# Sines and cosines of the carry pre-pass: one quarter computed, three rotated, and fewer weight conversions inside the projection loop

## The chip, the cores and the metric

The kernel runs on the 8 cores of one Trainium2 chip. Each core works on its own half of one of four sequences, with no traffic between cores. The metric is the time of one execution on the device, in microseconds (us), taken from the slowest core.

## The reference, cut to what matters

The layer adds three things to its input: an attention-like branch with a running sum over positions, a five-matrix feed-forward branch, and the input itself. What the change touches is the running sum:

```python
magnitude = jax.nn.sigmoid(jnp.einsum('bsd,ed->bse', x, W_mag) + b_mag) * 5.0
phi = random_phases[None, None, :] * position * 0.01
cos_phi = jnp.cos(phi)
sin_phi = jnp.sin(phi)
weighted = magnitude * x
mem_r = jnp.cumsum(weighted * cos_phi, axis=1)
mem_i = jnp.cumsum(weighted * sin_phi, axis=1)
acc_mag = jnp.cumsum(magnitude, axis=1)
```

x is (4, 4096, 1024) and is normalized first. Behind it come layer norm over 4096 concatenated features, W1 with gelu, W2, and the other branch: `silu(w1 x) * (w2 x)`, then h1 and h2 (4096 x 4096, both with gelu), then w3. The result is the sum of both branches and x.

## The kernel before

A core holds 2048 tokens, in NP = 4 parts of M = 512 tokens; features lie on the 128 partitions, in 8 blocks of 128. A core that has the second half of a sequence needs the three sums (real, imaginary, magnitude) over the first half. Every core computes these sums, and a mask clears them where they are not wanted. So the program has a prelude before its four main parts:

1. Statistics of the normalization for all chunks of 128 tokens, own half and previous half (`stats_chunk`, L372), then the normalized previous half is written to `big1` (`emit_prev_xnb`).
2. For each part `pp` of the previous half the projection by W_mag (`emit_wmag_prev`, L577): 8 output blocks, each 8 matmuls of 128x512 (L505), with sigmoid on ScalarE (L581) into `big2`. That makes 32 blocks, here called m0 to m31. Their weights (256 KB in bf16 each) come through the POOL DMA queue into two halves of `wstage`; the load of block m waits until the matmuls of block m-2 are done.
3. Between these weight loads the POOL queue issues copies that convert h1 from f32 to bf16, from DRAM to DRAM (`h1b<-h_t`, 32 copies of 1 MB in bf16, called converts here). `_wmag_hook` puts one convert behind every second load; what is left of the 32 is issued in one go behind the last load (L678), and here this is called the flush.
4. `emit_A0(0)` normalizes the first own part, and `emit_lite(pp)` (L596) makes the sums, here called lite. It goes through the 8 feature blocks in pairs: `seg_a` of the even one, `seg_a` of the odd one, then `seg_b` of both. `seg_a` forms the phase from a row of positions (`pos_p`, one SP DMA for each part into the same buffer), reduces it to one period in nine VectorE operations, and has ScalarE take sine and cosine (`emit_sincos`, L424). `seg_b` multiplies by sigmoid, x, cosine and sine and sums along the tokens.
5. `emit_A1(0)` (L695): 8 blocks by W_mag and 8 by W_q on the first own part, from four weight loads of 1 MB (2 x `wmag_t`, 2 x `wq_t`), on POOL behind the flush. Its sigmoid on ScalarE (L722) is queued behind all that lite puts on ScalarE, and writes over the parts of `big2` from which lite's parts 0 and 1 read. TensorE holds three output banks, so it can run three blocks before the first of these evacuations.
6. Behind the last `wq_t` load, POOL issues the 32 converts of h2 (L930), and behind those the first weights of W1.
7. `emit_mid(0)` (L729) makes the running sums of the first own part on VectorE, and needs ScalarE for logarithm, exponential and sine; `emit_ln2` and `emit_a3b_block` are the second layer norm. Only when its last block is normalized (L923) does TensorE start on W1 (`stream_projection`, L505).

From there on the four main parts run one after another, and TensorE sets the pace for most of it.

Each engine takes its instructions in the order of the program. A wait is a semaphore count on the engine's own instruction stream, and everything behind a waiting instruction waits with it. The order on POOL around the change is this:

```python
    for pp in range(NP):
        emit_wmag_prev(pp, hook=_wmag_hook)
    while _h1ch:
        _h1ch.pop(0)()
    B_CVH1.w = {"CVT": cnt["CVT"]}
    emit_A0(0)
    for pp in range(NP):
        emit_lite(pp)
...
    emit_A1(0)
    emit_convert(dr["h2b"], dr["h2_t"], DH, 0, 32, B_CVH2, "CV2")
    for _s in emit_mid(0, alt=True):
```

Of the kernel before, what the change touches and what calls it, by code (L numbers as in the profile page):

```python
# [18 lines left out]
PI_F = float(np.float32(np.pi))  # L19
# [5 lines left out]
CW1 = float(_c1)  # L25
# [31 lines left out]
def build_program(cfg: CFG):  # L57
# [183 lines left out]
    def a1b(q):  # L241
        return (q % 2) * 32 * M
# [350 lines left out]
    def tlbB(i):  # L593
        return B1REG[32 + i]

    def emit_lite(pp):  # L596
        uq = pp // 2
        base = sigp_base(pp)
        dop("sync", "LDP", xo[:, POS:POS + M],
            ap3(dr["pos_p"], pp * M, [[T, 128], [1, M]]), writes=[B_POS])  # L600

        def seg_a(b, sq, tf, tfb):
            V(lambda e, b=b, sq=sq: e.tensor_scalar(
                out=sf(sq, 2), in0=xo[:, POS:POS + M],
                scalar1=vec["v_rp"][:, b:b + 1],
                scalar2=0.01, op0=ALU.mult, op1=ALU.mult),
              reads=[B_POS, B_VEC["v_rp"]], writes=sfb(sq, 2))
            emit_sincos(sq, 2, 3, 4, 5, 0, 1, tf=tf, tfb=tfb)

        def seg_b(b, sq, tf, tfb):  # L610
            gsl = slice(base + b * M, base + (b + 1) * M)
            sreg = b2r_abs(gsl.start, gsl.stop)
            xnpb = xnp_blk(pp, b)
            xnp = big1[:, xnpb:xnpb + M]
            xnp_buf = mov_xnp_bufs_fn(pp)(b)
            V(lambda e, gsl=gsl, xnp=xnp: e.tensor_tensor(
                out=tf(2), in0=big2[:, gsl], in1=xnp, op=ALU.mult),
              reads=sreg + xnp_buf, writes=[tfb(2)])
            V(lambda e: e.tensor_tensor(
                out=tf(3), in0=tf(2), in1=tf(1), op=ALU.mult),  # L620
              reads=[tfb(2), tfb(1)], writes=[tfb(3)])
            V(lambda e, sq=sq: e.tensor_scalar(
                out=tf(4), in0=tf(3), scalar1=1.0, scalar2=None,
                op0=ALU.mult, op1=ALU.add, accum_out=sf(sq, 3, 1)),
              reads=[tfb(3)], writes=[tfb(4)] + sfb(sq, 3))
            V(lambda e, b=b, sq=sq: e.tensor_tensor(
                out=carries[:, b:b + 1], in0=carries[:, b:b + 1],
                in1=sf(sq, 3, 1), op=ALU.add),
              reads=sfb(sq, 3) + [B_CR], writes=[B_CR])
            V(lambda e: e.tensor_tensor(  # L630
                out=tf(3), in0=tf(2), in1=tf(0), op=ALU.mult),
              reads=[tfb(2), tfb(0)], writes=[tfb(3)])
            V(lambda e, sq=sq: e.tensor_scalar(
                out=tf(4), in0=tf(3), scalar1=1.0, scalar2=None,
                op0=ALU.mult, op1=ALU.add, accum_out=sf(sq, 3, 1)),
              reads=[tfb(3)], writes=[tfb(4)] + sfb(sq, 3))
# [12 lines left out]

        for bp in range(4):  # L650
            seg_a(2 * bp, uq, tl, tlb)
            seg_a(2 * bp + 1, 1 - uq, tlB, tlbB)
            seg_b(2 * bp, uq, tl, tlb)
            seg_b(2 * bp + 1, 1 - uq, tlB, tlbB)

    def emit_A0(pm):
        pbase = pm * M
# [13 lines left out]

    def _wmag_hook():
        _wg[0] += 1
        if _wg[0] % 2 == 0 and _h1ch:
            _h1ch.pop(0)()
    for pp in range(NP):
        emit_wmag_prev(pp, hook=_wmag_hook)
# [561 lines left out]
```

How the kernel before makes its waits and increments, by code:

```python
def build_program(cfg: CFG):  # L57
# [149 lines left out]
        def cl(e, fn=fn, waits=waits, sem=sem):  # L207
            for s, v in waits:
                e.wait_ge(sems[s], v)
            fn(e).then_inc(sems[sem], 1)
# [12 lines left out]
        def cl(e, out_ap=out_ap, in_ap=in_ap, waits=waits, sem=sem):  # L223
            for s, v in waits:
                e.wait_ge(sems[s], v)
            e.dma_start(out=out_ap, in_=in_ap).then_inc(sems[sem], 16)
# [886 lines left out]
                    in0=uf(q, 8, XC),  # L1113
                    in1=obuf[:, b * M + c * XC:b * M + (c + 1) * XC], op=ALU.add),
                  reads=[ubuf(q, 8)] + oreg, writes=ob_bufs(buf))
            gc = (pbase + c * XC) // XC
            dop("sync", f"STS{buf}",
                ap3(dr["y_fm"], gc * (128 * 8 * XC), [[8 * XC, 128], [1, 8 * XC]]),
                ap3(big2f, ob_f(buf), [[32 * M, 128], [1, 8 * XC]]),
                reads=ob_bufs(buf))
    t0_, t1_ = cnt["STS0"], cnt["STS1"]
    q_["sync"].append(lambda e: e.wait_ge(sems["STS0"], t0_))
    q_["sync"].append(lambda e: e.wait_ge(sems["STS1"], t1_))
    block = es.enter_context(nc.Block())
```

## Time and profile before

| | us |
|---|---|
| median of 2 runs | 5042.46 |
| the two runs | 5096.01 and 4988.91 |
| the profiled execution | 4983.59 |
| its span on core 2, the slowest | 4982.0 |
| spans of the other cores | 4960.1 to 4974.8 |

The times are those of the slowest core. The profiled execution lies 1.6 us above its span. The page gives TensorE 71% of the span, VectorE 32%, ScalarE 19% and GpSimd 8%; these are averages over stages with different limits. The prelude (up to the first matmul of W1) is the first quarter of the span, and TensorE is mostly idle in it. In the rows below, PE is TensorE, PEld its weight loads, DVE is VectorE, ACT is ScalarE, POOL is GpSimd and SPq is the DMA queue of SyncE. "L505" is line 505 of the kernel. A timeline row has start, duration, engine, line, operation, destination and source, count, and in brackets the idle time of the engine just before it with what ended it.

### The profile page before, as it was taken

To read this page: it belongs to the slowest core of one execution; us is meant where nothing else is said; L and a number is where in the kernel's file an instruction comes from. 1 tells how busy PE (TensorE), PEld (TensorE's weight loads), DVE (VectorE), ACT (ScalarE), POOL (GpSimd) and SP (SyncE) were. 2 spreads that over 40 slices of the span, in tenths; PEclk is the share of its full clock that TensorE was granted. 3 is DMA by queue.
4 is the path that set the end of the run, shared out by engine and by line. 5 is a ranking of instruction groups with operands and counts; after the bars stand their busy time and mean duration, and the time that the engine had idled before them with its cause. 6 is when DMAs were issued, how large, how long until landed. Compare 5 with 4: busy or idle time off the path is not lost.

```text
span 4982.0 us, 46203 instructions; the slowest of 8 cores (4960.1 to 4982.0 us)
## 1 busy us (share of the span) xinstructions
PE 3551.4 (71%) x15210; PEld 1545.9 (31%) x15504; DVE 1616.9 (32%) x3773; ACT 924.5 (19%) x1243; POOL 399.8 (8%) x756
## 2 busy tenths in 40 slices
PE   3334000133887999877789997887999878899994
PEld 2211000001333444233334442332444333344441
DVE  2342588763013441250234404203443051100003
ACT  1110111220012331201133311011332200110000
POOL 0001000100020000001200000011000000210000
PEclk9986555656998999789999997998999889999997
DMA  3259950998685444366844443767444356844443
GB/s 82 72 116 140 112 61 13 118 110 111 117 127 123 147 152 152 76 128 119 135 133 153 148 149 68 142 114 121 152 149 152 102 105 136 125 143 152 152 135 80
DMA packets 125700, 600.89 MB, mean 121 GB/s; under 512 B 15867, under 2 KB 15900, under 8 KB 78364
## 3 DMA queue, kind: packets, MB, share of 16 engines
q0 software_dynamic: 108288, 545.31, 52.2%
q1 hardware_dynamic: 17180, 52.60, 3.3%
q8 instruction: 132, 2.16, 0.2%
q14 instruction: 100, 0.82, 0.1%
HBM read 866.29 MB, written 75.50 MB: 189 GB/s over the span
## 4 chain that ended last, share of the span: by engine, by line
PE 56%; DMA 20%; DVE 13%; issue 7%; ACT 1%; DVEq 1%; SPq 0%; POOLq 0%; ACTq 0%
PE ps L505 45%; DMA wstage<-w_t 9%; DMA wstage<-fw_t 5%; PE ps L998 2%; PE ps L989 2%; PE ps L716 2%; PE ps L895 1%; DMA xo<-x_fm 1%; PE ps L885 1%; DVE xo L473 1%; DMA wstage<-wmag_t 1%; DMA xo<-xp_fm 1%; DMA wstage<-h2b 1%; DMA wstage<-wq_t 1%; DMA xo<-pos_p 1%
## 5 line engine op out<-in xcount | busy, mean ns | idle before, releaser
L505 PE MATMUL ps<-big,wstage 128*128 128x512 bf16 x11790 | 2705.1, 389 | 440.9 <-DMA wstage<-w_t 156.6
L505 PEld LDWEIGHTS ps<-big,wstage 128*128 128x128 bf16 x12032 | 1190.1, 100 | 1959.7 <-issue 652.6
L716 PE MATMUL ps<-xn_hi,wstage 128*128 128x512 bf16 x504 | 122.7, 404 | 440.5 <-ACT big L722 176.6
L1008 DVE SCALAR_TENSOR_TENSOR big<-ps,svv_s,big 128x512 bf16<-128x512 f32 x128 | 96.1, 751 | 961.3 <-PE ps L998 961.3
L998 PE MATMUL ps<-xn_hi,wstage 128*128 128x512 bf16 x1002 | 242.2, 382 | 34.9 <-DMA wstage<-fw_t 29.3
L989 PE MATMUL ps<-xn_hi,wstage 128*128 128x512 bf16 x1002 | 239.9, 379 | 30.9 <-DMA wstage<-fw_t 25.2
L328 DVE COPY big<-ps 33x128 f32<-33x128 f32 (+1 forms) x36 | 11.8, 327 | 628.0 <-PE ps L895 526.2
L716 PEld LDWEIGHTS ps<-xn_hi,wstage 128*128 128x128 bf16 x512 | 51.8, 103 | 511.4 <-issue 460.4
L1050 ACT ACTIVATE big<-ps,svv_h2s 128x512 bf16<-128x512 f32 x128 | 87.9, 687 | 627.9 <-PE ps L505 627.6
L1072 DVE SCALAR_TENSOR_TENSOR obuf<-ps,svv_s,obuf 128x512 f32<-128x512 f32 x32 | 24.0, 750 | 554.6 <-PE ps L505 554.4
L895 PE MATMUL ps<-big,sel_b_sb 128*33 128x512 bf16 x128 | 73.5, 574 | 172.3 <-ACT big L891 142.8
L226 POOL DMA_DIRECT2D wstage<-w_t x128 | 67.7, 529 | 1439.6 <-PE ps L505 1309.4
L1034 ACT ACTIVATE big<-ps,svv_h1s 128x512 bf16<-128x512 f32 x128 | 87.9, 687 | 471.3 <-PE ps L505 470.7
L226 POOL DMA_DIRECT2D wstage<-fw_t x256 | 135.3, 528 | 404.1 <-PE ps L998 156.6
L1003 ACT ACTIVATE big<-ps,svv_s 128x512 f32<-128x512 f32 x128 | 87.9, 687 | 420.0 <-PE ps L989 420.0
L998 PEld LDWEIGHTS ps<-xn_hi,wstage 128*128 128x128 bf16 x1024 | 96.1, 98 | 169.8 <-issue 67.7
L396 PE MATMUL ps<-big,sel_a_sb 128*33 128x128 bf16 x256 | 32.4, 307 | 161.4 <-ACT big L388 108.1
L989 PEld LDWEIGHTS ps<-xn_hi,wstage 128*128 128x128 bf16 x1024 | 95.0, 97 | 165.3 <-issue 62.9
L784 DVE TENSOR_TENSOR big<-big 128x512 f32<-128x512 f32 x32 | 22.1, 690 | 366.7 <-ACT big L768 366.7
L949 ACT ACTIVATE big<-ps,svv_b 128x512 bf16<-128x512 f32 x64 | 44.0, 687 | 493.4 <-PE ps L505 493.3
L226 POOL DMA_DIRECT2D wstage<-h1b x128 | 67.8, 530 | 834.1 <-PE ps L505 757.0
L226 POOL DMA_DIRECT2D wstage<-h2b x128 | 67.7, 529 | 831.7 <-PE ps L505 780.7
(135 smaller groups left out, 2509.1 us busy)
## 6 DMA issues: line engine op xcount, KB each, us to landing
wstage<-h1b POOLq DMA_DIRECT2D x128, 1024.0 KB, 5.1
wstage<-h2b POOLq DMA_DIRECT2D x128, 1024.0 KB, 5.1
wstage<-w_t POOLq DMA_DIRECT2D x96, 1024.0 KB, 8.9
wstage<-fw_t POOLq DMA_DIRECT2D x256, 256.0 KB, 5.0
h1b<-h_t POOLq DMA_DIRECT2D x32, 1024.0 KB, 22.4
h2b<-h_t POOLq DMA_DIRECT2D x32, 1024.0 KB, 157.8
xo<-x_fm SPq DMA_DIRECT2D x48, 512.0 KB, 4.7
xo<-xp_fm SPq DMA_DIRECT2D x32, 512.0 KB, 3.5
```

The costliest lines, as they stand in the source:

```text
L226: e.dma_start(out=out_ap, in_=in_ap).then_inc(sems[sem], 16)
L473: V(lambda e, b=b, buf=buf, c=c: e.tensor_tensor(out=xst_blk(buf, b, XC), in0=xst_blk(buf, b, XC), in1=mu_ap_fn(c), op=ALU.subtract), read ...
L505: last = e.matmul(psum[bank][:, 0:NMOV], wt_ap, mov_fn(k), start=(k == 0), stop=(k == K - 1))
L716: last = e.matmul(psum[bank][:, 0:NMOV], wt_ap, mov_xn(k), start=(k == 0), stop=(k == KD - 1))
L885: TE(lambda e, gsb=gsb, first=first: e.matmul(psum[3][0:33, 0:NMOV], sel_a[:], big1[:, gsb:gsb + M], start=first, stop=False), reads=breg ...
L895: TE(lambda e, slot=slot, last=last, q=q: e.matmul(psum[3][0:33, 0:NMOV], sel_b[:], big2[:, sq_off(q, slot):sq_off(q, slot) + NMOV], start ...
L989: last = e.matmul(psum[bankA][:, 0:NMOV], wt_ap, mov_xn(k), start=(k == 0), stop=(k == KD - 1))
L998: last = e.matmul(psum[bankB][:, 0:NMOV], wt_ap, mov_xn(k), start=(k == 0), stop=(k == KD - 1))
L1003: S(lambda e, m=m, bankA=bankA, ctxb=ctxb: e.activation(out=big1f[:, (ctxb // 2):(ctxb // 2) + M], in_=psum[bankA][:, 0:NMOV], func=AF.Sil ...
L1008: V(lambda e, m=m, bankB=bankB, yb=yb, ctxb=ctxb: e.scalar_tensor_tensor(out=big2[:, yb + m * M:yb + (m + 1) * M], in0=psum[bankB][:, 0:NM ...
L1034: S(lambda e, m=m, bank=bank, ctxb=ctxb: e.activation(out=big1[:, ctxb + m * M:ctxb + (m + 1) * M], in_=psum[bank][:, 0:NMOV], func=AF.Gel ...
L1050: S(lambda e, m=m, bank=bank, yb=yb: e.activation(out=big2[:, yb + m * M:yb + (m + 1) * M], in_=psum[bank][:, 0:NMOV], func=AF.Gelu, scale ...
```

## The change

The phase of part `pp` is that of part 0 plus a constant for each feature, 0.01 x 512 x pp x random phase. The change uses this:

- `emit_rot_scalars` is new. It computes sine and cosine of these constants for parts 1 to 3, on tiles of 128 x 8: three rounds of ten VectorE operations and two ScalarE sines. Within a round the reduction is that of `emit_sincos`. It stands between `emit_A0(0)` and the first `emit_lite`. A round writes a buffer from which the sine of the round before reads.
- In part 0 `seg_a` is as before, but sine and cosine go to 16 blocks of `big1` (`sc_store`), where they are kept.
- In parts 1 to 3 `seg_a` has four VectorE operations on 128 x 512 in bf16, two TENSOR_SCALAR and two SCALAR_TENSOR_TENSOR, and nothing on ScalarE. The `pos_p` loads of these parts are still issued, but nothing reads them.
- The odd blocks of a pair have their temporaries in the first blocks of `big1`, since the old place is taken by `sc_store`.
- `_wmag_hook` puts a convert behind every third weight load instead of every second one: 10 in the loop instead of 16, and 22 at once behind the last load instead of 16. The first convert, which was issued at the very start of the program behind the first two loads (neither waits), now stands behind the third, which waits for the first matmuls.

```diff
+    def tlB0(i, n=M):
+        return big1[:, i * M:i * M + n]
...
+    def sc_store(b, j, n=M):
+        base = a1b(1) + (2 * b + j) * M
+        return big1[:, base:base + n]
...
+    def emit_rot_scalars():
...
+        for jx in range(3):
+            V(lambda e, jx=jx: e.tensor_scalar(
+                out=s8(2), in0=vec["v_rp"][:], scalar1=0.01 * M * (jx + 1),
+                scalar2=None, op0=ALU.mult),
+              reads=[B_VEC["v_rp"]], writes=s8b(2))
+            V(lambda e: e.tensor_scalar(out=s8(3), in0=s8(2), scalar1=INV2PI,
+                                        scalar2=0.5, op0=ALU.mult, op1=ALU.add),
+              reads=s8b(2), writes=s8b(3))
...
+            S(lambda e, jx=jx: e.activation(
+                out=scf[:, 24 + 8 * jx:24 + 8 * jx + 8], in_=s8(3),
+                func=AF.Sin),
+              reads=s8b(3), writes=[B_SCF])
...
+            S(lambda e, jx=jx: e.activation(
+                out=scf[:, 8 * jx:8 * jx + 8], in_=s8(4), func=AF.Sin,
+                bias=epsc[:, 1:2], scale=1.0),
+              reads=s8b(4) + [B_EPS], writes=[B_SCF])
...
     def emit_lite(pp):
         uq = pp // 2
         base = sigp_base(pp)
         dop("sync", "LDP", xo[:, POS:POS + M],
             ap3(dr["pos_p"], pp * M, [[T, 128], [1, M]]), writes=[B_POS])
 
-        def seg_a(b, sq, tf, tfb):
-            V(lambda e, b=b, sq=sq: e.tensor_scalar(
-                out=sf(sq, 2), in0=xo[:, POS:POS + M],
-                scalar1=vec["v_rp"][:, b:b + 1],
-                scalar2=0.01, op0=ALU.mult, op1=ALU.mult),
-              reads=[B_POS, B_VEC["v_rp"]], writes=sfb(sq, 2))
-            emit_sincos(sq, 2, 3, 4, 5, 0, 1, tf=tf, tfb=tfb)
-
-        def seg_b(b, sq, tf, tfb):
+        def chain(b):
+            if b % 2 == 0:
+                return uq, tl, tlb
+            return 1 - uq, tlB0, tlbB0
+
+        def seg_a(b):
+            sq, tf, tfb = chain(b)
+            if pp == 0:
+                V(lambda e, b=b, sq=sq: e.tensor_scalar(
+                    out=sf(sq, 2), in0=xo[:, POS:POS + M],
+                    scalar1=vec["v_rp"][:, b:b + 1],
+                    scalar2=0.01, op0=ALU.mult, op1=ALU.mult),
+                  reads=[B_POS, B_VEC["v_rp"]], writes=sfb(sq, 2))
+                emit_sincos(sq, 2, 3, 4, 5, 0, 1,
+                            tf=lambda i, b=b: sc_store(b, i),
+                            tfb=lambda i, b=b: sc_store_b(b, i))
+            else:
+                jx = pp - 1
+                cc = scf[:, 8 * jx + b:8 * jx + b + 1]
+                sc = scf[:, 24 + 8 * jx + b:24 + 8 * jx + b + 1]
+                V(lambda e, b=b, cc=cc: e.tensor_scalar(
+                    out=tf(4), in0=sc_store(b, 0), scalar1=cc, scalar2=None,
+                    op0=ALU.mult),
+                  reads=[sc_store_b(b, 0), B_SCF], writes=[tfb(4)])
+                V(lambda e, b=b, sc=sc: e.scalar_tensor_tensor(
+                    out=tf(0), in0=sc_store(b, 1), scalar=sc, in1=tf(4),
+                    op0=ALU.mult, op1=ALU.add),
+                  reads=[sc_store_b(b, 1), B_SCF, tfb(4)], writes=[tfb(0)])
+                V(lambda e, b=b, sc=sc: e.tensor_scalar(
+                    out=tf(4), in0=sc_store(b, 0), scalar1=sc, scalar2=None,
+                    op0=ALU.mult),
+                  reads=[sc_store_b(b, 0), B_SCF, tfb(4)], writes=[tfb(4)])
+                V(lambda e, b=b, cc=cc: e.scalar_tensor_tensor(
+                    out=tf(1), in0=sc_store(b, 1), scalar=cc, in1=tf(4),
+                    op0=ALU.mult, op1=ALU.subtract),
+                  reads=[sc_store_b(b, 1), B_SCF, tfb(4)], writes=[tfb(1)])
+
+        def seg_b(b):
+            sq, tf, tfb = chain(b)
+            if pp == 0:
+                sin_ap, sin_b = sc_store(b, 0), sc_store_b(b, 0)
+                cos_ap, cos_b = sc_store(b, 1), sc_store_b(b, 1)
+            else:
+                sin_ap, sin_b = tf(0), tfb(0)
+                cos_ap, cos_b = tf(1), tfb(1)
...
-            V(lambda e: e.tensor_tensor(
-                out=tf(3), in0=tf(2), in1=tf(1), op=ALU.mult),
-              reads=[tfb(2), tfb(1)], writes=[tfb(3)])
+            V(lambda e, cos_ap=cos_ap: e.tensor_tensor(
+                out=tf(3), in0=tf(2), in1=cos_ap, op=ALU.mult),
+              reads=[tfb(2), cos_b], writes=[tfb(3)])
...
         for bp in range(4):
-            seg_a(2 * bp, uq, tl, tlb)
-            seg_a(2 * bp + 1, 1 - uq, tlB, tlbB)
-            seg_b(2 * bp, uq, tl, tlb)
-            seg_b(2 * bp + 1, 1 - uq, tlB, tlbB)
+            seg_a(2 * bp)
+            seg_a(2 * bp + 1)
+            seg_b(2 * bp)
+            seg_b(2 * bp + 1)
...
     def _wmag_hook():
         _wg[0] += 1
-        if _wg[0] % 2 == 0 and _h1ch:
+        if _wg[0] % 3 == 0 and _h1ch:
...
     emit_A0(0)
+    emit_rot_scalars()
     for pp in range(NP):
         emit_lite(pp)
```

## Rows read from the trace of the kernel before

**Rows 1.** Busy us by stretch: PE, PEld, DVE, ACT, POOL; PEclk, DMA share, GB/s.
```profile
500.00:690.00 190.00, 15.09 (x48) 5.42 (x47) 124.75 (x307) 24.61 (x36) 10.89 (x21) 0.54 0.98 113
690.00:860.00 170.00, 0.03 (x1) 0.00 (x0) 140.67 (x348) 21.01 (x31) 0.00 (x0) 0.51 0.01 3
895.00:1200.00 305.00, 39.54 (x68) 7.33 (x68) 197.01 (x390) 64.79 (x93) 0.89 (x2) 0.51 0.99 112
1166.00:1186.00 20.00, 0.00 (x0) 0.00 (x0) 0.00 (x0) 0.00 (x0) 0.00 (x0) 0.50 0.93 105
```

**Rows 2.** Timeline around the start of W1, POOL, DVE and PE.
```profile
878.05 0.74 POOL L226 DMA_DIRECT2D wstage<-wq_t  x1 [6.53 <-PE ps L716]
878.78 16.02 POOL L226 DMA_DIRECT2D h2b<-h_t  x32
...
1164.06 0.41 DVE L923 TENSOR_SCALAR big<-big,svv_lng,svv_lnb 128x512 bf16<-128x512 bf16 x1
...
1201.66 15.58 PE L505 MATMUL ps<-big,wstage 128*128 128x512 bf16 x62 [97.32 <-issue]
```

**Rows 3.** DMA issues, 895 to 1200: count, KB each, us to landing.
```profile
wstage<-w_t POOLq DMA_DIRECT2D x2, 1024.0 KB, 305.4
```

**Rows 4.** Timeline of PE, A1's first blocks.
```profile
682.94 7.09 PE L716 MATMUL ps<-xn_hi,wstage 128*128 128x512 bf16 x24 [168.37 <-DVE big L446]
...
866.66 10.84 PE L716 MATMUL ps<-xn_hi,wstage 128*128 128x512 bf16 x39 [176.63 <-ACT big L722]
```

**Rows 5.** Timeline of DVE in lite, and its first wait in mid.
```profile
518.00 0.42 DVE L619 TENSOR_TENSOR invt<-invt 128x512 bf16<-128x512 bf16 x1 [79.85 <-ACT invt L459]
...
613.00 0.48 DVE L603 TENSOR_SCALAR big<-xo,svv_rp 128x512 f32<-128x512 f32 x1 [21.62 <-DMA xo<-pos_p]
...
634.87 0.48 DVE L603 TENSOR_SCALAR big<-xo,svv_rp 128x512 f32<-128x512 f32 x1
...
641.11 0.48 DVE L603 TENSOR_SCALAR big<-xo,svv_rp 128x512 f32<-128x512 f32 x1
...
656.38 0.48 DVE L603 TENSOR_SCALAR big<-xo,svv_rp 128x512 f32<-128x512 f32 x1
...
872.87 0.16 DVE L645 TENSOR_TENSOR carries<-carries,big 128x1 f32<-128x1 f32 x1
...
897.68 0.69 DVE L784 TENSOR_TENSOR big<-big 128x512 f32<-128x512 f32 x1 [8.17 <-ACT big L768]
```

**Rows 6.** Groups by line and shape, DVE: count, busy, mean ns, idle.
```profile
L923 DVE TENSOR_SCALAR big<-big,svv_lng,svv_lnb 128x512 bf16<-128x512 bf16 x32 | 13.2, 412 | 3.8 <-DVE big L919 0.5
...
L435 DVE SCALAR_TENSOR_TENSOR big<-big 128x512 f32<-128x512 f32 x24 | 16.6, 692 | 2.5
...
L630 DVE TENSOR_TENSOR invt<-invt 128x512 bf16<-128x512 bf16 x12 | 5.0, 418 | 0.0
```

**Rows 7.** Timeline of the projection loop over the previous half, POOL and PE.
```profile
314.08 0.51 POOL L226 DMA_DIRECT2D h1b<-h_t  x1
...
330.25 5.92 PE L505 MATMUL ps<-big,wstage 128*128 128x512 bf16 x16 [9.47 <-DMA wstage<-wmag_t]
...
446.94 5.60 PE L505 MATMUL ps<-big,wstage 128*128 128x512 bf16 x16 [7.44 <-DMA wstage<-wmag_t]
...
451.05 0.55 POOL L226 DMA_DIRECT2D wstage<-wmag_t  x1 [9.98 <-PE ps L505]
...
504.12 8.27 POOL L226 DMA_DIRECT2D h1b<-h_t  x17
...
509.53 5.03 PE L505 MATMUL ps<-big,wstage 128*128 128x512 bf16 x15 [6.48 <-DMA wstage<-wmag_t]
```

**Rows 8.** Timeline of the first 23 us, SP and POOL.
```profile
2.73 0.52 POOL L226 DMA_DIRECT2D h1b<-h_t  x1
...
8.18 5.19 SPq L226 DMA_DIRECT2D mask_sb<-mask  x1
...
17.75 0.35 SPq L226 DMA_DIRECT2D sel_a_sb<-sel_a  x1
```

More of the change, by code:

```diff
@@ L101, in build_program @@
     vec = {nm: sbt("sv" + nm, [128, w], F32) for nm, w in VEC_SHAPES}
+    scf = sbt("scf", [128, 48], F32)
     mask_sb = sbt("mask_sb", [128, 1], F32)
@@ L170, in build_program @@
     B_MASK, B_EPS = Buf("mask"), Buf("eps")
+    B_SCF = Buf("scf")
     B_CVH1 = Buf("cvh1")
@@ L594, in tlbB, with tlbB0, sc_store_b, s8 @@
         return B1REG[32 + i]
+    def tlB0(i, n=M):
+        return big1[:, i * M:i * M + n]
+    def tlbB0(i):
+        return B1REG[i]
+    def sc_store(b, j, n=M):
+        base = a1b(1) + (2 * b + j) * M
+        return big1[:, base:base + n]
+    def sc_store_b(b, j):
+        return B1REG[32 + 2 * b + j]
+    def emit_rot_scalars():
+        def s8(i):
+            return sf(0, i, 8)
+        def s8b(i):
+            return sfb(0, i)
+        def s8i(i):
+            return si32(0, i, 8)
+        for jx in range(3):
[6 more added lines that the diff above has]
+              reads=s8b(2), writes=s8b(3))
+            V(lambda e: e.tensor_copy(out=s8i(5), in_=s8(3)),
+              reads=s8b(3), writes=s8b(5))
+            V(lambda e: e.tensor_copy(out=s8(3), in_=s8i(5)),
+              reads=s8b(5), writes=s8b(3))
+            V(lambda e: e.scalar_tensor_tensor(out=s8(5), in0=s8(3),
+                                               scalar=-CW1, in1=s8(2),
+                                               op0=ALU.mult, op1=ALU.add),
+              reads=s8b(3) + s8b(2), writes=s8b(5))
+            V(lambda e: e.scalar_tensor_tensor(out=s8(4), in0=s8(3),
+                                               scalar=-CW2, in1=s8(5),
+                                               op0=ALU.mult, op1=ALU.add),
+              reads=s8b(3) + s8b(5), writes=s8b(4))
+            V(lambda e: e.tensor_scalar(out=s8(5), in0=s8(4), scalar1=-PI_F,
+                                        scalar2=None, op0=ALU.is_lt),
+              reads=s8b(4), writes=s8b(5))
+            V(lambda e: e.scalar_tensor_tensor(out=s8(3), in0=s8(5),
+                                               scalar=TWO_PI_F, in1=s8(4),
+                                               op0=ALU.mult, op1=ALU.add),
+              reads=s8b(5) + s8b(4), writes=s8b(3))
+            S(lambda e, jx=jx: e.activation(
+                out=scf[:, 24 + 8 * jx:24 + 8 * jx + 8], in_=s8(3),
+                func=AF.Sin),
+              reads=s8b(3), writes=[B_SCF])
+            V(lambda e: e.tensor_scalar(out=s8(5), in0=s8(3), scalar1=PI_F / 2,
+                                        scalar2=None, op0=ALU.is_gt),
+              reads=s8b(3), writes=s8b(5))
+            V(lambda e: e.scalar_tensor_tensor(out=s8(4), in0=s8(5),
+                                               scalar=-TWO_PI_F, in1=s8(3),
+                                               op0=ALU.mult, op1=ALU.add),
+              reads=s8b(5) + s8b(3), writes=s8b(4))
+            S(lambda e, jx=jx: e.activation(
+                out=scf[:, 8 * jx:8 * jx + 8], in_=s8(4), func=AF.Sin,
+                bias=epsc[:, 1:2], scale=1.0),
+              reads=s8b(4) + [B_EPS], writes=[B_SCF])
@@ new lines, in seg_a @@
+        def seg_a(b):
[19 more added lines that the diff above has]
+                    out=tf(0), in0=sc_store(b, 1), scalar=sc, in1=tf(4),
+                    op0=ALU.mult, op1=ALU.add),
+                  reads=[sc_store_b(b, 1), B_SCF, tfb(4)], writes=[tfb(0)])
[7 more added lines that the diff above has]
+                  reads=[sc_store_b(b, 1), B_SCF, tfb(4)], writes=[tfb(1)])
@@ L629, in seg_b @@
               reads=sfb(sq, 3) + [B_CR], writes=[B_CR])
-            V(lambda e: e.tensor_tensor(
-                out=tf(3), in0=tf(2), in1=tf(0), op=ALU.mult),
-              reads=[tfb(2), tfb(0)], writes=[tfb(3)])
+            V(lambda e, sin_ap=sin_ap: e.tensor_tensor(
+                out=tf(3), in0=tf(2), in1=sin_ap, op=ALU.mult),
+              reads=[tfb(2), sin_b], writes=[tfb(3)])
             V(lambda e, sq=sq: e.tensor_scalar(
```

## The prediction

> **What bounds the kernel now.** All numbers are of core 2, the slowest. I read the page first: TensorE is nearly idle in the first quarter of the span. So I read the busy time by stretch there [rows 1]. The DMA engines are full from 500 to 690 (share 0.98, 113 GB/s) and from 895 to 1200 (0.99, 112 GB/s), and empty from 690 to 860 (0.01), where only DVE works: 140.7 of 170 us. The reader is to see two full stretches of DMA with a hole between them, and lite on DVE in the hole.
>
> Next, what ends the prelude. In the timeline DVE's last normalization starts at 1164.06, yet PE begins W1 only at 1201.66, and the row names no releaser [rows 2]. The DMA issues do: the first two W1 loads took 305.4 us to land [rows 3], since they lie behind the 32 converts of h2, issued at 878.78 [rows 2]. So W1 waits for this DMA chain, and DVE is 37 us ahead of it. The chain is as late as the second `wq_t` load, issued at 878.05 [rows 2], behind which the converts of h2 stand on POOL. That load waits for A1's matmuls, and these stood still: PE ran three blocks at 682.94 and sat 176.6 us until ACT had evacuated a bank at 866.66 [rows 4]. ACT was not busy. Its queue held lite's sines of parts 1 to 3, each of which waits for DVE. So lite holds up DVE's own path and, through ACT, the DMA path. The question is how far each comes forward, and whether the DMA engines have room.
>
> Two prices from this. A convert costs 9.4 us of full DMA engines (1.049 MB at 112 GB/s [rows 1]). From the second `wq_t` load to W1 it is 1201.66 - 878.05 = 323.6 us [rows 2], with a load at either end and the 32 converts between; nothing in the change touches this piece.
>
> **The DMA chain, part by part.**
>
> *Start.* The first convert was issued at 2.73; then two small SP loads that otherwise issue in 0.35 us took until 17.75 from 8.18 [rows 8]. Without the convert there, these two give back 17.75 - 8.18 - 0.7 = 8.9 us, and the statistics behind them start that much earlier. I take 8.7; the bounds are 0 and 9.
>
> *Loop.* Before, the queue was always full: five pairs of blocks from 446.94 to 509.53, 12.5 us each [rows 7], that is one convert (9.4) and two loads (1.55 each). With one convert in three blocks a full queue would need 9.4 + 4.7 = 14.1 us. But only two loads can stand behind a convert, and the next convert stands behind the third load, which waits for a matmul that needs the first of these two. So the queue runs empty each time. That price is seen once: the convert issued at 314.08 into a nearly empty queue let PE go on at 330.25, 16.2 us later; then 4.1 us from a block's start to the next load (446.94 to 451.05) and 0.5 for the issue [rows 7]: 20.8, with a load of x in it. I take 20, nearer to this row, since the new loop has just this order; bounds 14.1 and 22. The ten converts have nine periods: 180 us. The first is issued one block earlier than the row at 314.08 shows, and to stay simple I keep that time less the start: 305.4. The last two blocks start at 305.4 + 180 + 16.2 = 501.6, against 509.53. The loop is thus no faster; it is 8 us early by the start alone.
>
> *Flush.* 17 converts (that of the hook and 16 more) were issued together at 504.12 [rows 7], and from 509.53 to A1's first matmul at 682.94 it took 173.4 us [rows 4]. Now there are 22: 5 x 9.4 = 47 more, 220.4. A1 starts at 722.0, 39 later than before. This is what the hook takes away. The Trainium skill (DMA: Bandwidth & Descriptors, section Anatomy of one DMA — SWDGE (gpsimd) path) has a fit of 2.0 us plus bytes over 436 GB/s for a DMA of this queue, as an estimate 4.4 us for 1 MB. By it the five converts would cost 22, and the result below would be 25 us earlier. The rows disagree, with 9.4 for this copy that casts from DRAM to DRAM, and the measurement decides.
>
> *A1.* In parts 1 to 3 ACT has nothing any more, so the evacuations run as soon as blocks are done. What they overwrite is read for the last time in lite's part 1, which ends near 669 (below). 24 matmuls took 7.09 us [rows 4], 2.4 a block. Four blocks need 9.5; the second weight load lands 9.4 after the first; four more blocks 9.5. The second `wq_t` load is issued at 722.0 + 19 = 741, against 878.05: 137 earlier. W1 could start at 1201.66 - 137 = 1065.
>
> **DVE's path.** Before, DVE came back to lite at 518.00 after waiting 79.9 us for ACT, and finished at 873.03: 355.0 us [rows 5]. Four terms change it.
> - A seg_a took 641.11 - 634.87 = 6.24 us, a pair with both seg_b 21.51 [rows 5]. The new one has four operations in a row. For TENSOR_SCALAR in bf16 the row is 0.41 [rows 6]. For SCALAR_TENSOR_TENSOR all in bf16 there is no row: f32 takes 0.69, and a two-input product in bf16 0.42 [rows 6]. I take 0.69, the same operation. With 0.1 between dependent ones that is 2.4; bounds 1.9 and 3.2 (all four at 0.69). 24 x (6.24 - 2.4) = 92 saved.
> - The wait of 21.6 us for part 1's positions [rows 5] is gone, since nothing reads them. The load of mid's positions stands behind three such loads on SP. Each such load is issued when the old positions were last read; the stalled one landed some 21.6 + 15.3 = 37 us after that (the wait, and the two seg_b ahead of it, 21.51 - 6.24). From 600, when part 0 is done, four of them take until 748, before mid needs them.
> - The rotation scalars stand ahead of lite on DVE. Round 2 waits for the sine of round 1, which on ACT is behind the loop's last sigmoid. So two rounds, 20 operations, run after that point. The nearest row is 0.16 for 128 x 1 [rows 5], with its gap 0.27: 5.3 us; bounds 3 and 16.
> - The first pair's two seg_a used to run in that wait and now stand behind it: 2 x 6.24 = 12.5.
>
> Lite now takes 355.0 - 92 - 21.6 + 5.3 + 12.5 = 259, from 510 (8 early): it ends at 769, 104 early. Part 1 ends at 510 + 18 + 4 x 21.5 + 4 x 13.8 = 669. From lite's end to the last normalization it was 1164.5 - 873.0 = 291.4. The 8.2 us in which mid waited for ACT behind A1 [rows 5] go, since A1 is through by 741 + 9.4 + 9.5 = 760: 283. DVE is done at 1052, 13 ahead of the DMA chain, so the DMA chain sets W1's start at 1065.
>
> **The sum.** 4983.59 (the profiled execution, 1.6 above its span) - 137 = 4847. The shown median, 5042.46, is of two runs, 4988.91 and 5096.01; the profiled one stands 5 below the first. I forecast an execution like these two, and put it at 4850. Nothing after W1's start is touched.
>
> **Rivals.**
> - *The loop fills its queue* (14.1 a period). Then it ends 53 us earlier, and DVE with it: W1 at 1012, 4794. For it: the queue was always full before. Against it: the third load's wait. Chance 0.12.
> - *The hook costs more.* Periods of 22 and no gain at the start: the last blocks at 314.1 + 198 + 16.2 = 528, W1 at 1091. DVE, with its operations at the dear end too (3.2 a seg_a: 19; scalars: 11), 1052 + 27 + 30 = 1109: 4891. Chance 0.12; a third of it lies above the 2% line.
> - *A1 still waits for lite,* through the blocks that its evacuations overwrite. Then the second `wq_t` load comes at lite's end + 5 = 774, as before [rows 2, 5], and W1 at 774 + 323.6 = 1098: 4880. For it: 176.6 us of such a wait [rows 4]. Against it: ACT's order was the cause, and part 1 ends 50 us before. Chance 0.05.
> - *What is won is given back behind W1's start.* 3780 us follow; 1% there is 38 us, which leaves 99 of 137, and 3.6% leaves nothing: 4885 to 4985. Nothing in the rows points to it, chance 0.05.
> - *Slower: converts run slower beside DVE.* 54 converts (22 and 32) now run almost wholly beside DVE. If each took 137 / 54 = 2.5 us more (11.9 instead of 9.4), nothing would be left; at 13.8 the kernel would be 100 us slower, 5085. Against it: 112 GB/s with DVE busy 197 of 305 us, and 105 with DVE idle from 1166 to 1186 [rows 1]. Chance 0.03. The Trainium skill (SBUF — State Buffer, section SBUF: two separate sides) speaks for it: while DVE runs an operation that uses both ports, GpSimd can't write the descriptors of POOL's DMAs. The trace does not bear that out here: the 32 converts were issued in 16.02 us, 0.5 each, with DVE at work [rows 2].
>
> **How the numbers follow.** My own case has 0.63, 4825 to 4875. The range takes in the full queue and the dear hook, from 4794 to 4896 (4891 and the 5 us above). About 2% (100 us) is what a measurement of this kernel can tell from no change. Faster by more than that: 0.63 + 0.12 + 0.08 + 0.03 of the third = 0.86; within 2%: 0.11; slower: 0.03.
>
> **What the changed kernel's profile would show.** Lite: seg_a of parts 1 to 3 at 2.4 us, no wait for positions, end near 769. The loop's last blocks near 502, with DMA gaps of some 5 us in each period. A1's first matmul near 722, and no wait of PE for ACT there. The hole in the DMA share shrinks from 170 us to some 20. The second `wq_t` load near 741, W1 near 1065, DVE's last normalization shortly before. It would be wrong if A1 still waits for ACT, if the 22 converts end much later than 715, or if DVE's last normalization comes after the W1 loads land.

## The result, and the profile after

The changed kernel is faster: the ratio of its time to that of the kernel before is 0.9647, with a 95% interval of 0.9628 to 0.9667. The profiled execution took 4823.24 us against 4983.59, which is 160 less; its slowest core is now core 7 with a span of 4821.6, and core 2 has 4795.5. The forecast was 4850, from a sum with a gain of 137. The time lies 1.8 below the prediction's own case (4825 to 4875) and inside its whole range (4794 to 4896). The sign and the two paths came out as predicted; one term of the sum, the period of the loop, was too large, and so the gain came out larger. Executions of either kernel in which four or all cores had a lower granted clock, and took some per cent longer, are left out, and of `start_conv`, which has no others, only cores 0 to 3 are used.

The rows below are of core 2, as in [rows 1 to 8]. Lines have moved: L505 is now L507, L716 is L820, L923 is L1027. First the busy time by stretch of the changed kernel (PE, PEld, DVE, ACT, POOL; then PEclk, DMA share, GB/s):

```profile
500.00:690.00 190.00, 0.00 (x0) 0.00 (x0) 158.34 (x419) 10.28 (x16) 0.00 (x0) 0.50 1.00 115
690.00:860.00 170.00, 34.12 (x127) 13.96 (x129) 146.28 (x325) 40.67 (x56) 18.47 (x36) 0.58 0.94 115
895.00:1047.00 152.00, 39.02 (x67) 7.27 (x67) 80.77 (x163) 27.34 (x42) 0.00 (x0) 0.50 0.98 114
```

The hole in the DMA share from 690 to 860, 0.01 in [rows 1], is filled: 0.94. Next the timeline of the changed kernel, PE, POOL and DVE, in order of time:

```profile
466.17 0.51 POOL L228 DMA_DIRECT2D h1b<-h_t  x1
...
472.44 10.76 POOL L228 DMA_DIRECT2D h1b<-h_t  x22
...
480.88 4.42 PE L507 MATMUL ps<-big,wstage 128*128 128x512 bf16 x10 [9.50 <-DMA wstage<-wmag_t]
...
489.18 0.17 DVE L625 TENSOR_SCALAR big<-big 128x8 f32<-128x8 f32 x1 [75.82 <-ACT scf L647]
...
494.24 0.48 DVE L677 TENSOR_SCALAR big<-xo,svv_rp 128x512 f32<-128x512 f32 x1
...
705.20 16.72 PE L820 MATMUL ps<-xn_hi,wstage 128*128 128x512 bf16 x63 [218.43 <-DMA wstage<-wmag_t]
...
722.47 0.74 POOL L228 DMA_DIRECT2D wstage<-wq_t  x1 [6.17 <-PE ps L820]
723.20 15.90 POOL L228 DMA_DIRECT2D h2b<-h_t  x32
...
747.20 0.16 DVE L748 TENSOR_TENSOR carries<-carries,big 128x1 f32<-128x1 f32 x1
...
1025.99 0.41 DVE L1027 TENSOR_SCALAR big<-big,svv_lng,svv_lnb 128x512 bf16<-128x512 bf16 x1
1047.94 15.84 PE L507 MATMUL ps<-big,wstage 128*128 128x512 bf16 x62 [81.30 <-issue]
```

A1's matmuls run in one go at 705.20, where [rows 4] had a stop of 176.6 us for ScalarE. The second `wq_t` load goes out at 722.47 instead of 878.05, and W1 starts at 1047.94 instead of 1201.66 [rows 2]. VectorE is done at 1026.4, 21.5 ahead of W1. The row of W1 names no releaser; the DMA issues do, as in [rows 3] (735 to 745):

```profile
wstage<-w_t POOLq DMA_DIRECT2D x2, 1024.0 KB, 305.6
```

The first of these two loads is issued at 738.74, behind the converts of h2, and so lands near 1044: the weights are still the later of the two.

Over all eight cores W1 starts at 1204.3 before and 1042.0 after (means), 162.3 earlier. From W1's start to the end of the span it is 3763.8 before and 3766.7 after. So the gain lies wholly ahead of W1 and is kept.

### The profile page after: what moved, and what is told of

The parts are those of the page before. It is cut to its first block, busy times and chain, and to the rows that moved or that the text cites. A ratio compares the mean times of both kernels' runs of the same rounds, so it can differ in the third digit from the quotient of the medians.

```text
span 4821.6 us, 46111 instructions; the slowest of 8 cores (4795.5 to 4821.6 us)
## 1 busy us (share of the span) xinstructions
PE 3570.2 (74%) x15504; PEld 1547.0 (32%) x15504; DVE 1545.3 (32%) x3659; ACT 896.5 (19%) x1201; POOL 399.7 (8%) x756
## 4 chain that ended last, share of the span: by engine, by line
PE 58%; DMA 20%; DVE 13%; issue 7%; ACT 1%; DVEq 1%; SPq 0%; POOLq 0%; ACTq 0%; POOL 0%
PE ps L507 47%; DMA wstage<-w_t 9%; DMA wstage<-fw_t 5%; PE ps L1093 2%; PE ps L1102 2%; PE ps L999 1%; PE ps L820 1%; PE ps L989 1%; DVE xo L475 1%; DMA xo<-x_fm 1%; DMA wstage<-wmag_t 1%; DMA xo<-xp_fm 1%; PE ps L398 1%; PE ps L333 1%; ACT big L390 1%
## 5 line engine op out<-in xcount | busy, mean ns | idle before, releaser
L507 PE MATMUL ps<-big,wstage 128*128 128x512 bf16 x12032 | 2721.8, 389 | 384.0 <-DMA wstage<-w_t 157.1
L507 PEld LDWEIGHTS ps<-big,wstage 128*128 128x128 bf16 x12032 | 1189.8, 100 | 1919.6 <-issue 595.5
L820 PE MATMUL ps<-xn_hi,wstage 128*128 128x512 bf16 x512 | 122.4, 403 | 320.0 <-DMA wstage<-wmag_t 222.5
L820 PEld LDWEIGHTS ps<-xn_hi,wstage 128*128 128x128 bf16 x512 | 51.8, 102 | 390.6 <-issue 338.9
```

The lines of the kernel that those rows point to most:

```text
L507: last = e.matmul(psum[bank][:, 0:NMOV], wt_ap, mov_fn(k), start=(k == 0), stop=(k == K - 1))
L820: last = e.matmul(psum[bank][:, 0:NMOV], wt_ap, mov_xn(k), start=(k == 0), stop=(k == KD - 1))
```

## The experiments

The table has means over the eight cores, in us: when A1 and W1 start, and from W1's start to the end of the span ("rest"). The last column is the time of the profiled execution, set by the slowest core.

| kernel | A1's first matmul | second wq_t load | W1 | rest | profiled time |
|---|---|---|---|---|---|
| before | 683.9 | 880.5 | 1204.3 | 3763.8 | 4983.6 |
| hook_only | 691.4 | 859.8 | 1183.2 | 3761.3 | 4964.6 |
| rot_only | 690.0 | 707.0 | 1059.7 | 3769.4 | 4848.3 |
| act_gate | 703.6 | 746.0 | 1068.0 | 3764.6 | 4858.2 |
| after | 701.3 | 718.0 | 1042.0 | 3766.7 | 4823.2 |
| one_at_a_time | 696.2 | 713.1 | 1036.6 | 3767.3 | 4822.1 |
| a1_first | 427.1 | 520.2 | 959.8 | 3871.4 | 4875.1 |
| a1_stats | 433.2 | 525.3 | 965.1 | 3780.1 | 4761.9 |

**Which part of the change does what.** The first two runs take one part each.

```diff
 rot_only (changed kernel)
-        if _wg[0] % 3 == 0 and _h1ch:
+        if _wg[0] % 2 == 0 and _h1ch:
 hook_only (kernel before)
-        if _wg[0] % 2 == 0 and _h1ch:
+        if _wg[0] % 3 == 0 and _h1ch:
```

> The changed kernel with the converts of h1 behind every second weight load again (16 and a flush of 17), so the rotations alone. Theory A (two chains, the later of which sets W1): the loop is that of before, last two blocks at 512.6 (before, core 7), A1 at 684, no wait for ScalarE, second wq_t load 16.5 later at 701, W1's weights there at 701 + 323.5 = 1024. But lite starts 36 us later than in the changed kernel (476.6 there), so VectorE's last normalization moves from 1021 to 1057: W1 at 1058 against 1044, released by VectorE and not by the weights; time 14 above the changed kernel, 4837. Theory B (the prediction's: the hook costs 39 us of flush, the DMA chain alone counts): W1 at 1026, 18 below the changed kernel, 4805.

Core 7 started W1 at 1058.70 (1058 expected by theory A), and 4848.3 is 25 above the changed kernel. On core 2 the trace of `rot_only`, POOL, DVE and PE:

```profile
709.34 0.74 POOL L228 DMA_DIRECT2D wstage<-wq_t  x1 [6.37 <-PE ps L820]
...
1059.31 0.41 DVE L1027 TENSOR_SCALAR big<-big,svv_lng,svv_lnb 128x512 bf16<-128x512 bf16 x1
...
1060.24 4.95 PE L507 MATMUL ps<-big,wstage 128*128 128x512 bf16 x12 [60.32 <-DVE big L1027]
```

Here the row does name a releaser, VectorE's last normalization. The weights would have been there at 709.34 + 324 = 1033. So with the rotations alone VectorE's path is the bound; theory B falls. It bears the prediction's name, but the prediction takes the later of two paths: with the start and the loop of before, its VectorE path ends at 1052 + 8 = 1060, against 1060.24 measured.

> The kernel before with nothing but the hook of the change: a convert behind every third weight load, 10 in the loop and 22 in the flush. Theory A: the loop's last two blocks come at 477 instead of 513 and lite starts 36 us earlier; A1 at 704 still waits for ScalarE behind lite's sines, so the second wq_t load comes 36 earlier, at 845, and W1 at 1170 instead of 1206: 4984 - 36 = 4948. Theory B (the loop is 8 us earlier by the start alone, as the prediction has it): W1 at 1198, 4975. Theory C (the longer flush counts already here): A1 at 704 would be 21 later and W1 with it, 5005.

W1 came 21.1 earlier, between A's 36 and B's 8. Theory C falls: A1 came 7.5 later, yet W1 earlier. Lite did start 41 earlier (the last two blocks at 470.8 instead of 512.1, means). The waits of DVE in lite on core 2, us in total, times, longest:

```profile
DVE invt L619 <- ACT invt L459: 63.4, 1, 63.4
DVE big L603 <- DMA xo<-pos_p: 40.4, 2, 20.8
```

There are now two waits for positions, where [rows 5] had one of 21.6: lite began so early that a second of its position loads fell into the flush. 41 - 19 = 22, as measured. This also says what the rotations do beside saving operations: the changed kernel has no such wait.

The hook alone gives 21, the rotations alone 145, both 162. By the prediction's sums the hook, on top of the rotations, puts W1 from 1060 to 1065; measured, it brings W1 from 1059.7 to 1042.0.

**Was ScalarE's order the gate of A1?**

```diff
+                if pp == NP - 1 and b == 7:
+                    S(lambda e: e.activation(out=gate[:], in_=tf(1, 1),
+                                             func=AF.Identity),
+                      reads=[tfb(1)], writes=[B_GATE])
```

> The changed kernel with one small ScalarE copy (128x1) behind the last rotation of lite's part 3, so that ScalarE's queue holds something of lite again; its result is not used. Theory A (ScalarE's order was the gate of A1): PE runs three blocks of A1 at 704 and waits until the copy at about 732 (the last pair of lite starts at 728); the second wq_t load comes some 11 us later, at 744 instead of 720.5, and W1 at 1068 instead of 1044: 24 above the changed kernel, 4846. Theory G (the buffers that A1 overwrites were the gate, or the weights): no change, 4823.

PE and ScalarE in `act_gate`, core 7:

```profile
698.87 6.85 PE L826 MATMUL ps<-xn_hi,wstage 128*128 128x512 bf16 x24 [224.04 <-DVE big L699]
...
727.11 0.20 ACT L708 ACTIVATE gate<-big 128x1 f32<-128x1 bf16 x1 [165.35 <-DVE big L703]
...
729.46 10.37 PE L826 MATMUL ps<-xn_hi,wstage 128*128 128x512 bf16 x40 [23.74 <-ACT big L832]
```

Three blocks, then a wait of 23.74 for ScalarE, which itself waited for VectorE until 727.11 to make one copy of 128x1. W1 was 26 later (24 expected), and the rest unchanged. One instruction of lite on ScalarE's queue is enough, though it is only 0.20 us of work.

**Why was the loop faster than predicted?** The trace has the packets of each convert, 32 of 32 KB. Their times, added up and divided by the 16 engines, are what the convert takes of the DMA engines. On core 2 of the changed kernel that is 4.9 to 6.8 us for seven of the ten converts in the loop (8.1 to 9.0 for the other three), and 8.3 to 9.7 in the flush. Two groups of runs ask why.

```diff
 two_cores, even_cores, one_core: ids = [0, 1], [0, 2, 4, 6], [0]
-    res = run_bass_kernel_spmd(nc, in_maps, core_ids=list(range(8)))
+    res = run_bass_kernel_spmd(nc, [in_maps[i] for i in ids], core_ids=ids)
 one_at_a_time
-        _h1ch.pop(0)()
+        _h1ch.pop(0)(extra=[("CVT", cnt["CVT"])])
```

> The changed kernel on cores 0 and 1 alone; the other six cores' share of the output is not computed. Disputed: why a convert took about 5 us in the loop but 9.4 in the flush. Theory D (a bandwidth that a pair of neighbouring cores shares): with both cores of a pair at work the flush is as slow as on eight cores, 22 converts in some 205 us, A1 some 227 us behind the loop's last two blocks. Theory E (a limit of the whole chip): with 2 of 8 cores a convert takes about 5 us, and A1 comes 22 x 5 + 20 = 130 us behind the last two blocks. Theory F (converts queued behind one another in one core's queue slow each other): 227, as on eight cores.

> The changed kernel on cores 0, 2, 4 and 6 alone; the other four cores' share of the output is not computed. Theory D (shared by a pair of neighbours): no neighbour works, a convert takes about 5 us in the flush too, and A1 comes some 130 us behind the loop's last two blocks; W1 then waits for VectorE, not for its weights. Theory E (whole chip): half the traffic, also about 130. Theory F (a core's own queue): 227 us, as on eight cores. Together with the run on two neighbours this tells the three apart: D is slow there and fast here, E fast in both, F slow in both.

> The changed kernel on core 0 alone; the other cores' share of the output is not computed. It settles whether neighbours have a part in the price of a convert, since a run on fewer cores may have put them beside each other. Theory D (bandwidth shared by neighbours): a convert takes about 5 us in the flush as well, A1 comes some 130 us behind the loop's last two blocks, W1 waits for VectorE near 1021. Theory F (a core's own queue: converts standing behind one another slow each other): the flush is that of eight cores, A1 227 us behind the last two blocks, W1 at 1044.

> The changed kernel on eight cores, where each convert of the flush waits until the one before it has landed. Theory F (own queue): a convert alone takes about 5 us and 2 to 3 for the round through the wait, 22 of them some 165 instead of 205: A1 40 us earlier, at 664, the weights of W1 there at 1004, and W1 at 1022 with VectorE as the later one: 22 below the changed kernel, near 4800. Theory D (shared by neighbours): the neighbour fills each gap, a convert takes 9.4 or more, A1 comes at 704 to 760 and W1 at 1044 to 1100: 4823 to 4880.

Two cores and four cores were as slow as eight: A1 226.0 us behind the last two blocks on core 1 of the first, and 113 to 116 GB/s in the flush of both. That speaks against E: a limit of the whole chip would leave more for each of two. By its expectation `even_cores` would speak for F. But its trace numbers the cores 0 to 3, so whether they were neighbours is not shown, and the run does not tell D from F. One core alone does. The flush of `two_cores` (core 1), then that of `one_core`, busy time by stretch:

```profile
500.00:690.00 190.00, 0.00 (x0) 0.00 (x0) 158.27 (x421) 9.46 (x14) 0.00 (x0) 0.50 0.99 113
```

```profile
460.00:560.00 100.00, 0.00 (x0) 0.00 (x0) 82.61 (x211) 11.74 (x20) 0.25 (x1) 0.50 1.00 216
```

Timeline of `one_core`, PE and POOL:

```profile
448.01 10.69 POOL L228 DMA_DIRECT2D h1b<-h_t  x22
449.81 5.30 PE L507 MATMUL ps<-big,wstage 128*128 128x512 bf16 x15 [2.87 <-DMA wstage<-wmag_t]
...
567.16 16.83 PE L820 MATMUL ps<-xn_hi,wstage 128*128 128x512 bf16 x63 [112.05 <-DVE big L693]
...
995.31 4.90 PE L507 MATMUL ps<-big,wstage 128*128 128x512 bf16 x12 [60.05 <-DVE big L1027]
```

Alone, a core moves 216 GB/s where it moves 113 beside another: 1.049 MB / 216 GB/s = 4.9 us a convert, and A1 comes 117.4 us behind the last two blocks instead of 224. The whole program takes 4669.33, and from W1's start on 3672 instead of 3767, so the core gains behind W1 too. F falls, since the queue of this core is as long as before. The DMA share is full in both runs, at twice the rate in one: the engines are not the limit in the flush of eight cores. `one_at_a_time` was to tell D from F as well, and does not. POOL there, core 7, and the landing of its 22 converts (475 to 690):

```profile
494.61 0.49 POOL L228 DMA_DIRECT2D h1b<-h_t  x1 [8.59 <-DMA h1b<-h_t]
503.93 0.49 POOL L228 DMA_DIRECT2D h1b<-h_t  x1 [8.82 <-DMA h1b<-h_t]
```

```profile
h1b<-h_t POOLq DMA_DIRECT2D x22, 1024.0 KB, 8.9
```

With one convert under way at a time each takes 9.3 us, as D has it. But on a core alone too a convert in the loop needs 8.4 from issue to landing (row in the next section). F reckoned with 5 and a wait of 2 to 3; with 8.4 it comes to nearly the same as D. What the run does show is a flush no longer than before with a DMA share of only 0.71.

What is shown is a limit that two cores share: 113 GB/s of output for each of two, 226 together, and 216 for one alone. A convert reads 2.10 MB in f32 and writes 1.05 MB in bf16, so with both directions counted a core beside another has 3.15 / 9.3 = 338 GB/s and a core alone 3 x 216 = 648; with reads alone it is 226 and 432. The Trainium skill (HBM Reference, section Specifications (TRN2)) says that the two cores of a pair share the memory's bandwidth, about 358 GB/s for each when both stream and about 425 for one alone. The runs agree with the sharing; with the two figures they agree only if the first is taken for both directions and the second for reads. That the limit lies in the memory itself no run here shows.

**What the first convert at the start costs.**

```diff
-        if _wg[0] % 3 == 0 and _h1ch:
+        if (_wg[0] % 3 == 0 or _wg[0] == 2) and _h1ch:
```

> The changed kernel with one convert more at the program's start, behind the first two weight loads, as the kernel before has it; the flush has 21 instead of 22. Prediction's term: the start costs 8.7, so the first W_mag block comes at 308 instead of 300 and lite and VectorE's last normalization 8 later (1029). On the DMA chain one convert less in the flush gives back 9.4: A1 at 703, W1 at 1043. Since the weights are the later one, the time is that of the changed kernel within 2 us, 4823. Rival: both chains are 8 later, W1 at 1052, 4831.

On cores 0 to 3 the first W_mag block came at 309.8 instead of 299.5, so the start costs 10.3. One convert less in the flush gave back 8.8 (225.7 from its issue to A1 against 234.5), but the flush was issued 12.2 later, so A1 came 3.4 later, and W1 at 1050.5 against 1044.3 on the same cores: 6 later. That lies between the two expectations, nearer to the rival.

**The loads that nothing reads.**

```diff
+        if pp == 0:
+            dop("sync", "LDP", xo[:, POS:POS + M], ...
-        dop("sync", "LDP", xo[:, POS:POS + M], ...
```

> The changed kernel without the three position loads of parts 1 to 3 that nothing reads. In the changed kernel they lie in the flush, at some 37 us each from issue to landing, beside the 22 converts; so do the positions and the two x loads of the stage behind lite (512 KB each), which came after the flush before the change. Flush to A1 took 234 us there (mean of the cores), 8 more than the prediction's sum gives. Theory H (these loads take their bytes' share of the DMA engines): three loads of 256 KB less at 113 GB/s or more are up to 7 us less, so A1 comes 3 to 7 us sooner behind the flush, and W1 with it: 4816 to 4820. Theory I (VectorE's new bf16 operations slow the converts): flush to A1 stays at 234, 4823.

From the flush to A1 it took 231.6 instead of 234.0 (means of eight cores), 2.4 less, and W1 came at 1045.5 against 1042.0. The 2.4 is near the low end of H, but it did not reach W1 and is not told from the scatter between executions. How much the dead loads cost stays open; it is small.

**A better order.** With one part of the path on DMA and one on VectorE, both can be moved. `a1_first` takes the converts out of the loop, puts A1's first loads ahead of them, and 16 converts of h2 behind W1's start. `a1_stats` moves, instead of these 16, 14 converts of h1 into the statistics.

```diff
 both
-        if _wg[0] % 3 == 0 and _h1ch:
+        if False and _h1ch:
...
-    emit_convert(dr["h2b"], dr["h2_t"], DH, 0, 32, B_CVH2, "CV2")
+            if proj == 1 and between is not None:
+                between()          # in emit_A1(0): 20 converts (18 in a1_stats)
...
+    _cv(N2)                        # 28 converts (32 in a1_stats), then W1
 a1_stats, behind stats_chunk
+        if c % 2 == 1:
+            _cv(1, extra=[("VS", cnt["VS"])])
```

> The changed kernel with another order on the POOL queue: no convert in the loop; A1's two wmag_t loads straight behind the loop, then 20 converts of h1, A1's two wq_t loads, 12 of h1 and 16 of h2; the other 16 of h2 one by one behind every second W1 load and every fourth pair of loads of the two branches behind W2. Theory A (two chains): the loop's last two blocks at about 430 (VectorE normalizes x until 408), lite starts 50 us earlier than in the changed kernel and VectorE is done at 971 instead of 1021; the weights of W1 are there at 440 + 48 x 9.4 + 40 = 931, so VectorE sets W1's start at 972, 72 below the changed kernel: 4750. Rival (given back): the 16 converts behind W1's start take 9.4 each from W1's weight loads, up to 150 us: 4823 to 4900.

W1 started at 959.8, 82 earlier than after the change and released by VectorE, as theory A has it. But the rest took 3871.4 instead of 3766.7: 105 given back, 6.5 for each of the 16 converts (without cores 4 and 5, which took longest, 92 and 5.8). Its fastest execution took 4832.09 and that of the changed kernel 4808.97, so this order is no gain. PE in the first 202 us of W1 on core 2, first `a1_first` (958:1160):

```profile
L508 PE MATMUL ps<-big,wstage 128*128 128x512 bf16 x608 | 151.2, 414 | 109.9 <-DVE big L1035 59.9 <-DMA wstage<-w_t 49.9
```

In the changed kernel's first 183 us of W1 (1047:1230) the same row is

```profile
L507 PE MATMUL ps<-big,wstage 128*128 128x512 bf16 x627 | 148.1, 394 | 112.0 <-issue 81.3 <-DMA wstage<-w_t 28.8 <-ACT big L1053 1.0
```

PE waits 49.9 for weights instead of 28.8 and does fewer matmuls in a longer stretch. W1 already waits for its weights without any convert, so there is little room there.

> The order on the POOL queue of the run a1_first (no convert in the loop, A1's loads ahead of the converts), but the converts that stood behind W1's start go into the statistics stage: 14 converts of h1, one behind every second chunk of tokens, each held by POOL until VectorE is done with that chunk. The other 50 stand ahead of W1's weights. Theory A: the DMA engines have room there (share 0.23 to 0.29 in the first 300 us; two chunks take 14.9 us, a convert 9.4 at the most), so the statistics keep their pace, VectorE's last normalization is at 961 as in a1_first, the weights are there at about 957, W1 starts at 962 and nothing is given back behind it: 82 below the changed kernel, 4741. Rival: the converts hold up the loads of x, 9.4 for each in the worst case; then W1 comes up to 130 later, 4823 to 4870.

The ratio to the kernel before is 0.9485, with an interval of 0.9429 to 0.9541: faster than the changed kernel's 0.9647. Busy time by stretch of `a1_stats`, core 7:

```profile
0.00:300.00 300.00, 105.01 (x620) 81.30 (x620) 105.83 (x349) 54.05 (x95) 8.31 (x20) 1.00 0.60 123
300.00:430.00 130.00, 74.99 (x276) 27.94 (x276) 58.94 (x212) 25.66 (x38) 19.11 (x36) 0.91 0.59 111
```

The share of the first 300 us rose from 0.26 to 0.60, and the first W_mag block came at 303.0 instead of 299.4: 14 converts cost 3.6 us there. The loop, free of converts, is done at about 427. W1 starts at 965.1 (962 expected), released by VectorE, and the rest is 13 longer than after the change; why is not shown.

## Why the prediction was right, and where it was not

*What bounds it:* right. W1 waits for whichever is later, VectorE's last normalization or weights that stand behind the converts. `rot_only` shows the first case, the changed kernel the second.

*The gate of A1:* right, and shown by `act_gate`. The rival that A1 still waits for lite through the buffers fell.

*The loop:* this step failed. A period was to be 20 us and the loop "no faster". On core 2 the ten converts were issued from 304.81 to 466.17, nine periods of 17.9, and from the last to the last two blocks it took 14.7 instead of 16.2: 480.88 against 501.6, 20.7 early. The fault was to take one row, "with a load of x in it", as the price of all nine periods. Core 2 of the changed kernel, SP and POOL:

```profile
368.22 23.58 SPq L228 DMA_DIRECT2D xo<-x_fm  x4
...
404.00 0.51 POOL L228 DMA_DIRECT2D h1b<-h_t  x1
```

The first five periods, up to 404.00, took 19.8 each, as forecast. The last four took 15.5, nearer to the 14.1 of a full queue. Between the two the loads of x end: the last is issued by 391.8 and lands at 401.8. All eight cores show this step, with means of 18.6 and 15.6.

The converts became cheaper as well, in time of the DMA engines as above: 6.8 us for the one at 314.08 from which the price was read, 7.0 for the first five of the new loop (mean), 5.2 for the next four, and 4.9 to 5.1 for all of `one_core`. So a sparse convert often comes near the price of a core alone, well below the 9.4 of a full stretch. In `one_core`, where the price is the same throughout, the periods still go from 15.9 to 14.2 at this place. TensorE's mean granted clock rose on core 2 too, from 0.66 of full speed (300 to 405) to 0.79 (405 to 470). How much each is of the 4.3 us between the two kinds of period no run separates. Median landing of a convert in the loop, core 7 of the changed kernel (300 to 470), then core 0 in `one_core` (300 to 447):

```profile
h1b<-h_t POOLq DMA_DIRECT2D x11, 1024.0 KB, 10.7
```

```profile
h1b<-h_t POOLq DMA_DIRECT2D x10, 1024.0 KB, 8.4
```

*The price of a convert in the flush:* the prediction set an estimate of 4.4 us, worked out from the fit of the Trainium skill (DMA: Bandwidth & Descriptors, section Anatomy of one DMA — SWDGE (gpsimd) path), against its own row of 9.4, and went by the row. The flush bears the row out. The reason it gave, the kind of copy, is not the main one: the same copy took 4.9 from one to the next in `one_core`. From issue to landing it took 8.4 there, above the 4.4 of the fit.

*The flush:* 220.4 predicted, 480.88 to 705.20 = 224.3 measured. The 3.9 more go with loads that had come later before and now lie in the flush: in 500 to 700 there are three of `pos_p`, one of `pos_o` and two of `x_fm`, 2 MB in all. That they are the cause is only argued; `no_dead_pos` took away three loads of 256 KB and gained 2.4.

*A1 and the tail:* 17.3 against 19, and 1047.94 - 722.47 = 325.5 against 323.6.

The four differences, -20.7, +3.9, -1.7 and +1.9, make -16.6, and W1 came at 1047.9 instead of 1065. The other 6 us of the 160 are in which core is the slowest: core 2 before, with W1 at 1201.66, and core 7 after, with W1 at 1044.00. The ratio makes 0.0353 x 4989 = 176 us. The 16 more than in the profiled pair are put down to scatter between executions: 4983.59 lies below the fastest other one before (4988.91), and 4823.24 near the upper end of those after (4808.97 to 4825.33).

*The start:* 8.7 predicted, 10.3 by `start_conv`.

*VectorE:* right in its sums. One rotated `seg_a` on core 2; the fifth row is the first of the next one:

```profile
581.17 0.35 DVE L689 TENSOR_SCALAR invt<-big,scf 128x512 bf16<-128x512 bf16 x1
581.63 0.75 DVE L693 SCALAR_TENSOR_TENSOR invt<-big,scf,invt 128x512 bf16<-128x512 bf16 x1
582.49 0.35 DVE L697 TENSOR_SCALAR invt<-big,scf 128x512 bf16<-128x512 bf16 x1
582.96 0.75 DVE L701 SCALAR_TENSOR_TENSOR invt<-big,scf,invt 128x512 bf16<-128x512 bf16 x1
583.63 0.34 DVE L689 TENSOR_SCALAR big<-big,scf 128x512 bf16<-128x512 bf16 x1
```

It takes 583.63 - 581.17 = 2.46 (2.4 predicted, in other parts: 0.35 for 0.41, and 0.75 for 0.69). The rotation scalars took 494.24 - 489.18 = 5.1 (5.3). Lite took 747.4 - 489.2 = 258 (259), with no wait for positions. From there to the last normalization it is 279 (283). VectorE is done 21.5 ahead of the weights (13).

*The rivals:* what happened lies halfway between the forecast (4850) and "the loop fills its queue" (4794): that rival was half right, for the part of the loop behind the loads of x. "Given back behind W1" did not happen here, and did in `a1_first`. "Converts slower beside VectorE" fell: 115 GB/s with DVE busy for 158 of 190 us, where it was 113 with 125 of 190 [rows 1].

## What to carry to other kernels

A DMA's price holds for the company it was measured in: see which other loads, of this core and of its neighbour, run in the row it is read from, and whether they run through the whole stretch it is used for. When two paths meet at one start, read which is later in every variant, since a part that lengthens one (the flush) can gain by shortening the other (lite). Transfers that nothing waits for belong into a stage with a low DMA share that does not itself wait for loads; the statistics took 14 converts for 3.6 us, the stage of W1 took 16 for 105.

## What the runs showed of the hardware

- Two cores share a limit on copies within DRAM: 113 GB/s of output for each of two, 216 for one alone; two cores are as slow as eight. The DMA share read 0.99 at 113 GB/s and 1.00 at 216: a full share is not proof that the engines are the limit.
- SCALAR_TENSOR_TENSOR of 128x512 took 0.75 us all in bf16 with a scalar for each partition, and 0.69 in f32 with a constant [rows 6]; bf16 brought it nothing here. TENSOR_SCALAR with one scalar took 0.35 in bf16.
- An operation on 128 x 8 took 0.17 us, and a chain of them advances 0.27 each.
- A 256 KB load on the SP queue (`pos_p`, median of three, core 7) took 37.1 us to land beside the queue of converts in the flush, and 10.6 in `one_at_a_time`, where one convert was under way at a time.
